# Early units: row sums before the graph steps, and VectorE's own work between the pieces of logits

## The diff under test

TensorE no longer runs the first half of a slot's graph steps before the row sums: all of them stand between turning and weighing the pieces. The scores of unit v+5 are issued after the second piece of logits (the first, if there is only one). VectorE adds the output of the unit before after reading the first of several pieces, and spreads the weights after reading the second of three. The ring of gates grows from 8 to 9, the masks that ScalarE makes early are limited to those that need no step of the running slot, and one pass fewer is done in three slots (a pass more in four).

```diff
-SHORT_PASSES = 6
+SHORT_PASSES = 5
...
-    RG, RM, RA = 8, 5, 3
+    RG, RM, RA = 9, 5, 3
...
             def early_slot(v, graph):
                 n, before, nxt, ahead = unit(v), unit(v - 1), unit(v + 1), unit(v + AHEAD)
                 steps = steps_of(v) if graph else ()
-                first, second = steps[:(len(steps) + 1) // 2], steps[(len(steps) + 1) // 2:]
...
                     logits(n, c)
                     if c == 0 and before is not None:
                         out_part(before)
-                scores(ahead)
-                for s in first:
-                    graph_step(s)
+                    if c == min(1, chunks[n.t] - 1):
+                        scores(ahead)
                 if turned is not None:
                     pe.wait_ge(x3T_act, turned + 1)
                 sum_rows(nxt)
...
                     turn(n, c)
-                    for s in second[c * len(second) // nch:(c + 1) * len(second) // nch]:
+                    for s in steps[c * len(steps) // nch:(c + 1) * len(steps) // nch]:
                         graph_step(s)
...
                         a, b = masks_done(v), masks_done(v + 1)
-                        mid = min(a + 2, b)
+
+                        mid = max(a, min(b, RM + steps_done(v - 1) // 2))
...
             def slot(n, before, diag_for, ahead, v=None):
 
+                def between(c):
+
+                    if c == 0 and before is not None:
+                        add_part(before)
+                    if c == 1 and diag_for is not None:
+                        spread(diag_for)
+
...
                                                 ALU.mult, ALU.max, accum_out=smax[:, c:c + 1]).then_inc(s_read, 1)
+                        if not n.late:
+                            between(c)
                         continue
...
-                if before is not None:
+                if before is not None and (n.late or nch < 2):
                     add_part(before)
                 if v is not None and pass_before(v) is not None:
                     collect_pass(pass_before(v))
-                if diag_for is not None:
+                if diag_for is not None and (n.late or nch < 3):
                     spread(diag_for)
```

## What the kernel has to compute

```python
# graph layer, 4 heads of 32
e = leaky_relu(src[:, :, None] + dst.T[None, :, :], 0.2)
e = where(adj[:, None, :] > 0, e, -9e15)
x = x + layernorm(einsum('nhm,mhd->nhd', softmax(e), h)) * gamma + beta
# product keys, 8 heads of 128
q = (layernorm(x) @ Wq) * 128 ** -0.5
kv_scores, ind = top 16 of the sums of two top-16 lists of 128 scores, softmaxed
k = einsum('bnhk,bnhkd->bnhd', kv_scores, keys_table[ind])
v = einsum('bnhk,bnhkd->bnhd', kv_scores, values_table[ind])
x = x + softmax(causal(q @ k.T)) @ v @ Wo
```

## The kernel as it stood

| | before |
|---|---|
| device time, median of 3 (lowest, highest) | 4789.54 us (4788.38, 4795.92) |
| profiled execution, its time | 4790.8 us |
| span of its core | 4789.0 us |
| mean granted clock of TensorE | 0.924 |
| TensorE matmuls busy | 3990.8 us (83%) |
| VectorE busy | 3733.9 us (78%) |
| ScalarE busy | 1887.0 us (39%) |
| GpSimd busy | 3156.5 us (66%), 3328 gathers of 948 ns |
| GpSimd idle before gathers, put down to issue | 1015.0 us |

### Profiler output for the unedited kernel

One profiled execution on the slowest core, in us unless ns is written; L12 is line 12 of the kernel. 1 busy time (PEld: TensorE's weight loads), 2 busy tenths in 40 slices (PEclk: granted clock), 3 DMA queues, 4 the chain that ended last, 5 costly groups with the idle time before them and its releaser, 6 DMA issues.

```text
span 4789.0 us, 72459 instructions
## 1 busy us (share of the span) xinstructions
PE 3990.8 (83%) x22455; PEld 3205.4 (67%) x22455; DVE 3733.9 (78%) x12786; ACT 1887.0 (39%) x4941; POOL 3156.5 (66%) x3340
## 2 busy tenths in 40 slices
PE   3477677777777777777779999999999999999998
PEld 3366566666666665665567777777777777777776
DVE  7799998888887877767777777787777778777772
ACT  3344444343444434434323333434343343433433
POOL 0476666666666555555567777777777777777774
PEclk8688888888888888888999999999999999999999
DMA  2354554544444444444444343433433343343332
GB/s 75 92 166 144 153 154 146 150 148 135 150 140 148 138 130 140 140 129 134 126 136 120 106 119 106 119 106 106 119 106 118 106 119 106 106 119 106 106 106 73
DMA packets 281682, 592.19 MB, mean 124 GB/s; under 512 B 60480, under 2 KB 165056, under 8 KB 280000
## 3 DMA queue, kind: packets, MB, share of 16 engines
q0 software_dynamic: 159744, 436.42, 31.6%
q1 hardware_dynamic: 121536, 150.96, 9.9%
HBM read 572.85 MB, written 14.29 MB: 123 GB/s over the span
## 4 chain that ended last, share of the span: by engine, by line
PE 56%; DVE 19%; issue 11%; POOL 9%; ACT 3%; DMA 1%; DVEq 0%; POOLq 0%; ACTq 0%
PE ps L704 22%; PE ps L726 11%; PE ps L741 11%; POOL big L559 9%; PE ps L635 4%; DVE big L1118 4%; PE ps L731 3%; PE ps L637 2%; ACT big L961 1%; DVE big L1350 1%; PE ps L718 1%; DVE hit L1317 1%; DVE row_f L1319 1%; ACT big L937 1%; DVE hit L1315 1%
## 5 line engine op out<-in xcount | busy, mean ns | idle before, releaser
L559 POOL DMA_INDIRECT big<-kv_table,row_no x3328 | 3154.6, 948 | 1535.9 <-issue 1015.0
L704 PE MATMUL ps<-big 128*128 128x256 f32 x6656 | 1518.2, 387 | 38.4 <-DVE big L1333 16.6
L704 PEld LDWEIGHTS ps<-big 128*128 128x128 f32 x6656 | 1292.3, 196 | 229.1 <-issue 31.8
L635 PE MATMUL ps<-big 128*128 128x198 bf16 x2704 | 523.4, 307 | 497.1 <-DVE big L1118 494.2
L1350 DVE TENSOR_SCALAR_CACHE_REDUCE big<-ps 128x512 f32<-128x512 f32 x576 | 398.2, 692 | 646.7 <-PE ps L726 643.1
L741 PE MATMUL ps<-big 128*128 128x128 f32 x5616 | 760.7, 280 | 58.4 <-ACT big L961 41.9
L726 PE MATMUL ps<-big 128*128 128x512 f32 (+3 forms) x1568 | 722.4, 571 | 92.7 <-DVE big L1350 85.4
L950 ACT ACTIVATE big<-big,nmax 128x512 f32<-128x512 f32 (+3 forms) x784 | 521.0, 666 | 689.6 <-DVE nmax L1364 689.3
L741 PEld LDWEIGHTS ps<-big 128*128 128x128 f32 x5616 | 683.4, 192 | 111.2 <-ACT big L961 80.1
L635 PEld LDWEIGHTS ps<-big 128*128 128x128 bf16 x2704 | 308.3, 120 | 565.2 <-DVE big L1118 506.3
L961 ACT COPY big<-ps 128x512 f32<-128x512 f32 (+3 forms) x784 | 413.9, 543 | 459.0 <-PE ps L731 458.5
(11 more groups left out here) (148 smaller groups left out, 3835.2 us busy)
## 6 DMA issues: line engine op xcount, KB each, us to landing
big<-adj_cols SPq DMA_DIRECT2D x338, 256.0 KB, 3.6
big<-kv_table,row_no POOLq DMA_INDIRECT x3328
kv_spill<-big SPq DMA_DIRECT2D x48, 256.0 KB, 3.7
big<-kv_spill SPq DMA_DIRECT2D x8, 1536.0 KB, 7.5
big<-kv_spill SPq DMA_DIRECT2D x8, 1280.0 KB, 7.2
big<-kv_spill SPq DMA_DIRECT2D x8, 1024.0 KB, 6.0
big<-kv_spill SPq DMA_DIRECT2D x8, 768.0 KB, 5.0
big<-kv_spill SPq DMA_DIRECT2D x8, 512.0 KB, 4.2
```

Source lines behind the costliest of these rows:

```text
L559: nc.gpsimd.indirect_dma_start(rows_of(n)[:, k, :], None, kv_table[:, :], bass.IndirectOffsetOnAxis(ap=row_no[:, n.ring, k:k + 1], axis=0) ...
L635: pe.matmul(ps[:, B_G[nt], hh * HC:(hh + 1) * HC], gates[:, s % RG, hh, nt * P:(nt + 1) * P], split_flat[:, at:at + HC], start=(m == 0 and ...
L704: mm = pe.matmul(ps[:, B_KV, 0:256], diag[:, n.d, k, :], rows[:, k, :], start=(k == 0), stop=(k == TOPK - 1))
```

## Timing with the edit

Run time went down by 3.9%.

| | before | after |
|---|---|---|
| device time, median of 4 runs (lowest, highest) | 4790.21 us (4788.38, 4795.92) | 4603.79 us (4600.84, 4605.77) |
| ratio, with 95% interval | | 0.9608 (0.9592 to 0.9625) |
| span of the profiled execution | 4789.0 us | 4599.0 us |
| mean granted clock of TensorE | 0.924 | 0.941 |

The kernel is faster by 186 us, or 3.9%. All of it comes from the early units: from the maximum of unit 96 to the end, the two traces take 2245 and 2243 us.

What follows compares the result with a forecast made beforehand. VectorE's work was to set the early slots at 23 us: 143 us saved from 1200 to 2400 us, 26 from 600 to 1200, some 10 in the last slots against unseen coupling, about 170 in sum; 4620 us, 4560 to 4700.

Steps and rivals of the forecast that it cites:

- VectorE sets the slot afterwards: Early slots: VectorE's 20 us work, 1.1 gaps, about 1.2 waits for logits, some 0.7 unevenness make a 23 us slot.
- The stretch that carries the gain: The 46 slots from 1200 to 2400 us: each falls from 26.1 to 23.0 us, saving 143 us.
- The first units: First 17 slots give nearly nothing (VectorE at 92%); from 600 to 1200 us about 1 us a slot goes, 26 us.
- The last six units: The last few early slots: some 10 us gained.
- coupling that could not be seen: Over the early units: an unsized allowance, against which the last few slots' some 10 us were set.
- The waits for pieces: VectorE's waits for logits, 1200 to 2400 us: from 5.0 us a slot, about 1.2 us left.
- The price on ScalarE's side: Early slots: ScalarE now makes TensorE wait for the key copy, some 1 us, against 4.7 us of wait gone.
- the way to slower that was named: Early slots: masks and later maximum hold ScalarE, TensorE idles before transposes, 0.5 us more each: about 4838 us; slower 0.04.
- The clock: Early slots: named only in the slower case, TensorE idle before the transposes with the clock down; no size of its own.

## Review

### Why the prediction was right, and where its sizes were off

The forecast was 4620 us (4560 to 4700), 170 us faster; the measured time was 4603.79 us, 186 us faster.

**The main cause.** Before the change, TensorE stood idle in every early slot until VectorE had spread its diagonals and written a first gate (4.7 us a slot from 1200 to 2400 us), and did its row sums only behind the graph steps that needed the gates, while VectorE later stood idle for the next logits (5.0 us a slot). The engines took turns, and TensorE's graph steps behind its idle time ran at the low clock. With the row sums, which need nothing of this slot from VectorE, moved ahead, VectorE's part runs beneath them. With VectorE's order put back, so that TensorE's order is what is left of the change, the kernel took 4651.2 us instead of 4787.7 (the kernel before, run beside it), 136.5 us less; without the larger ring of gates and the sparser pass as well it was still 4657.0 us. The limit on early masks, which this order needs, stayed in both. VectorE's new order alone brought 48.9 us. Together that is 185.4 us of 186.4.

**VectorE sets the slot afterwards: right.** The forecast put the slot at 23.0 us from 1200 us on: 20 of work, 1.1 of gaps, 1.2 of waits for logits, 0.7 for slots that do not even out. In the trace after it is 22.9 us, VectorE busy 19.8 and idle 3.1. That the sum came so near is in part luck: of the idle time, the waits for logits were 1.7 and not 1.2, and the gaps and the unevenness together 1.3 and not 1.8. Direct proof: an extra VectorE instruction of 1.05 us per early unit, 101 us in all, cost 109.1 us after the change and 51.2 us before it.

**The stretch that carries the gain: right in size.** For the units whose slots stood between 1200 and 2400 us before, the forecast was 143 us; the same 46 units take 144 us less in the traces, whose spans differ by 190.0 us. This holds by unit, not by window, as the stretch itself moved.

**The first units: under-sized.** The forecast gave the stretch up to 600 us nearly nothing and the next 600 us 26 us, worked out as about 1 us a slot; these 18 and 26 units gained 6.7 and 36.0 us, the latter 1.4 us a slot. The term took VectorE's idle time there (3.2 us a slot) to shrink by a third, and it shrank more: in the window from 600 to 1200 us VectorE is busy 545.8 us instead of 515.7. This term was 17 us too small, as much as the whole forecast fell short by. The last six units, given some 10 us, gained 1.0. The sum of 170 stands about 9 us below its terms (143, 26 and 10) for coupling that could not be seen, and it was luck that this covered the miss.

**The waits for pieces: right in direction, mis-sized.** VectorE's waits for logits were to fall from 5.0 to 1.2 us a slot; they fell to 1.7. A part of the difference is TensorE's clock. From 1200 to 2300 us VectorE waited 17 times, 30.1 us in all, for a piece of 512 keys whose product took 1.49 to 2.08 us, at the low clock for all or some of it; at the full clock such a product takes 1.02 to 1.13 us. Against 1.13 us these products were 12.5 us too long, an estimate of 0.3 us a slot. The rest stays open.

**The price on ScalarE's side: over-sized, and elsewhere than expected.** The key copy, with the later maximum and the early masks ahead of it, was to make TensorE wait about 1 us a slot. From 1200 to 2300 us after the change, TensorE's own wait for that copy is 6.2 us over 48 slots, 0.1 us each. Another 12.8 us went in six slots with a finished graph block, where the row sums now wait for ScalarE's copy of the turned block, which comes behind the later maximum; together that is 0.4 us a slot. In the earlier units the price was near its size: up to 600 us the wait for the key copy is 24.2 us (1.1 before the change), and in the next 600 us it is 19.3 us, against 2.4 before:

```profile
PE ps L718 <- ACT big L937: 2.4, 11, 0.5
PE ps L718 <- ACT big L935: 19.3, 17, 3.3
```

So the way to slower that was named, TensorE idle in front of the transposes, did come about in the first units, but those units still became faster.

**The clock: left out of the sum.** The forecast named the clock only as a way to a slower kernel. It was at work in the kernel before: behind the idle 3.8 us of one slot, three matmuls of 198 columns started every 0.50 us at a granted clock of 0.50, and every 0.26 us later in the slot at 1.00. With eight unused matmuls put into that wait in 79 slots of the kernel before, the granted clock from 1200 to 2400 us went from 0.87 and 0.88 to 0.97 and the kernel became 65.7 us faster. This did not upset the sum much, because the sum was built on VectorE's load afterwards, not on what TensorE would save. It does not mean that the change brings 66 us of clock on top of the rest: the new order ends idle time and low clock in front of the graph steps at once, and VectorE's work caps what that yields.

**What stays open.** How the 136.5 us of TensorE's order divide between the wait and the clock: the kernel with the eight unused matmuls has the same turns of the engines, but its extra matmuls can outlast the wait in some slots, so 65.7 us is what that edit gives, not an exact share.

### What to carry to other kernels

Where two in-order engines feed each other, look for the piece of work on the waiting engine that needs nothing from the other in this round, and put it where the wait is; then size the result by the load of the engine that becomes the limit, not by the waits that vanish. Where nothing useful can be moved, count the clock as part of a wait's price: TensorE's matmuls behind the idle time took about twice as long here (0.50 us for three instead of 0.26). To learn which engine sets a stretch, add one known instruction to it and see how much of its time comes through (51 us of 101 before, 109 for 101 after).

### What the runs showed of the hardware

Useless work on TensorE made the kernel faster. With eight unused matmuls in front of the graph steps of 79 slots, 1264 matmuls more in its record (two for each), TensorE was busy 4170.0 us instead of the 3990.8 us of the kernel before; this kernel had a mean clock of 0.967 instead of 0.924 and took 65.7 us less.

The clock also fell behind an idle time of 2.11 us, though 3.62 us of unbroken matmuls (L767, the extra ones) stood before it. In this slot of the same kernel, TensorE's graph steps start at the full rate and go over to the half rate within the first microsecond. The granted clock is still 1.00 in the idle time, from 1926 to 1928 us, and 0.50 from 1928.5 to 1931.7 us:

```profile
1922.28 3.62 PE L767 MATMUL ps<-wc_sb,xT 128*128 128x256 f32 x16
1928.02 0.35 PE L635 MATMUL ps<-big 128*128 128x198 bf16 x2 [2.11 <-DVE big L1123]
1928.20 0.25 PE L637 MATMUL ps<-big 128*128 128x198 bf16 x1
1928.29 0.46 PE L635 MATMUL ps<-big 128*128 128x198 bf16 x2
1928.54 0.37 PE L637 MATMUL ps<-big 128*128 128x198 bf16 x1
1928.80 0.51 PE L635 MATMUL ps<-big 128*128 128x198 bf16 x2
```

In the changed kernel the low clock has moved rather than gone: behind 5.71 us of idle time in front of the second piece of logits, at a granted clock of 0.50 from 1917.0 to 1919.2 us, a product that takes 1.02 us elsewhere took 2.08 us, and VectorE, the limit by then, waited 1.91 us for it instead of the 0.95 us at the full clock. The mean clock is 0.941, not 1.
